# High halves of the normed rows written by ScalarE from the turned bank, in a fused two-layer cross-attention kernel

## What was changed

Four things. ScalarE writes `hT_hi` itself from the TURN bank (both chunks), and then `hT`; VectorE's two casts are gone, and its low halves wait for `hT`. In norms 1 and 2 ScalarE copies the AV bank into `x_sb`, and VectorE makes the rows from that copy. E(4) and E(0), and the first part of each MLP's fc1 (now three column blocks and not two), run all products that need only the high half before those that need the low half. The dummies are fewer: 4 and not 7 before E(4), 4 and 3 and not 7 and 5 after the turns of norms 2 and 3. Two table loads are moved besides: Gelu's to before `w_high(0, 2)`, Exp's to right after the first MLP.

```diff
-AHEAD, EARLY = 4, 2
+AHEAD, EARLY = 4, 3
-WARM_FOLD, WARM_LOGITS = 2, 7
-WARM_NORM, WARM_TURN = (9, 8), (7, 5)
+WARM_FOLD, WARM_LOGITS = 2, 4
+WARM_NORM, WARM_TURN = (9, 8), (4, 3)
...
+                if g % NG == 0:
+                    high(0); high(1); low(0)
+                else:
+                    high(0); low(0); high(1)
+                low(1).then_inc(sem("logit_mm"), 1)
...
-                for m in range(DC):
-                    for passes in (FC1_PASSES[:2], FC1_PASSES[2:]):
+                for passes in (FC1_PASSES[:2], FC1_PASSES[2:]):
+                    for m in range(DC):
                         for f in range(EARLY):
                             fc1(f, m, passes)
...
             def turned_norm(n):
                 act.wait_ge(sem("h_mm"), n + 1)
                 first = CONSTS["norm"][0] + n * 2 * DC
-                for m in range(DC):
-                    ins = A_(hT[:, m, :], ps[:, TURN, m * Q:(m + 1) * Q], ACT.Identity,
-                             scale=consts[:, first + m:first + m + 1], bias=consts[:, first + DC + m:first + DC + m + 1])
-                    ins.then_inc(sem("hT_done"), 1)
+                for dst, made in ((hT_hi, "hTh_done"), (hT, "hT_done")):
+                    for m in range(DC):
+                        A_(dst[:, m, :], ps[:, TURN, m * Q:(m + 1) * Q], ACT.Identity, scale=consts[:, first + m:first + m + 1],
+                           bias=consts[:, first + DC + m:first + DC + m + 1]).then_inc(sem(made), 1)
+
+            def sum_kept(n):
+
+                act.wait_ge(sem("stats_done"), QT * (n + 1))
+                A_(x_sb[:].rearrange("p t d -> p (t d)"), ps[:, AV, :], ACT.Copy).then_inc(sem("sum_kept"), 1)
...
-            bqk_high(4); pt_hi(3); kv_out(5); vw_hi(4); bqk_high(5); wk_hi(5); turned_norm(1)
+            bqk_high(4); pt_hi(3); kv_out(5); sum_kept(1); vw_hi(4); bqk_high(5); wk_hi(5); turned_norm(1)
...
-            pt_hi(5); w_high(0, 0); pt_hi(6); exp(7); w_high(0, 1); vw_hi(7); pt_hi(7); w_high(0, 2); w_high(0, 3)
+            pt_hi(5); w_high(0, 0); pt_hi(6); exp(7); w_high(0, 1); vw_hi(7); pt_hi(7)
+            A_(warm_act[:], ones[:, 0:1], ACT.Gelu)
+            w_high(0, 2); w_high(0, 3)
...
-            for part in range(len(W_PART)):
-                w_high(1, part)
+            w_high(1, 0); w_high(1, 1); w_high(1, 2); sum_kept(2); w_high(1, 3)
...
             mlp(0, ACT.Gelu)
+            A_(warm_act[:], ones[:, 0:1], ACT.Exp)
...
             q_stacked(0); k_stacked(0, 1)
-            A_(warm_act[:], ones[:, 0:1], ACT.Exp)
             q_stacked(1); k_stacked(1, 0); k_stacked(1, 1)
...
             def norm_rows(n):
                 dve.wait_ge(sem("rstd_done"), n + 1)
                 wait(dve, "h_mm", n)
+                if 0 < n < NORMS - 1:
+                    dve.wait_ge(sem("sum_kept"), n)
                 for qt in range(QT):
                     if n < NORMS - 1:
-                        ins = V.tensor_scalar(z_sb[:, qt, :], norm_source[n][:, qt, :], meanvar[:, qt, 0:1], rstd[:, qt, :],
+                        ins = V.tensor_scalar(z_sb[:, qt, :], x_sb[:, qt, :], meanvar[:, qt, 0:1], rstd[:, qt, :],
                                               ALU.subtract, ALU.mult)
...
             def norm_halves(n):
                 for m in range(DC):
                     dve.wait_ge(sem("hT_done"), DC * n + m + 1)
-                    V.tensor_copy(hT_hi[:, m, :], hT[:, m, :]).then_inc(sem("hTh_done"), 1)
-                    dve.wait_ge(sem("hTh_done"), DC * n + m + 1)
                     V.tensor_tensor(hT_lo[:, m, :], hT[:, m, :], hT_hi[:, m, :].bitcast(F32), ALU.subtract
                                     ).then_inc(sem("hTl_done"), 1)
```

More of the change, by code:

```diff
@@ L530, in E, with high @@
                 wait(pe, "sub_done", g)
-                for qt in range(QT):
+                def high(qt):
                     rows = slice(qt * P, (qt + 1) * P)
@@ L537, in E, with low @@
                         mm(ps[:, LOG + qt, 0:GC], ones_r[:], b[:, g % NG, :], False, False)
+                def low(qt):
                     pe.wait_ge(sem("hTl_done"), DC * (g // NG + 1))
                     for m in range(DC):
-                        ins = mm(ps[:, LOG + qt, 0:GC], hT_lo[:, m, rows], WK_hi[:, g % NG, m, :], False, m == DC - 1)
-                ins.then_inc(sem("logit_mm"), 1)
+                        ins = mm(ps[:, LOG + qt, 0:GC], hT_lo[:, m, qt * P:(qt + 1) * P], WK_hi[:, g % NG, m, :], False, m == DC - 1)
+                    return ins
+                if g % NG == 0:
[3 more added lines that the diff above has]
+                low(1).then_inc(sem("logit_mm"), 1)
             def Ft(g):
```

## The program it belongs to

```python
def _forward(x, xf_1, xf_2, ...):              # per core: x is 256 x 256, the context 64 x 256
    h = _layer_norm(x, ln1_scale, ln1_offset)
    x = x + _cross_attention(h, xf_1, ...)     # 16 heads of 128
    h = _layer_norm(x, ln2_scale, ln2_offset)
    x = x + _cross_attention(h, xf_2, ...)
    h = _layer_norm(x, ln_mlp_scale, ln_mlp_offset)
    h = gelu(h @ w_fc1 + b_fc1) @ w_fc2 + b_fc2      # 256 -> 1024 -> 256
    return x + h

# then one more attention block: the 256 rows attend to [context, rows], 16 heads of 16,
out = rmsnorm(attn_out, postnorm_w)
out = gelu(out @ mlp_w1 + mlp_b1) @ mlp_w2 + mlp_b2
return out + residual
```

## Where the time went without the edit

| | |
|---|---|
| time, median of 3 runs | 168.73 us (168.17 to 172.0) |
| the profiled execution, its own time | 168.59 us |
| its span, slowest core | 166.7 us (cores 165.7 to 166.7) |
| granted TensorE clock, mean by core | 0.997 to 1.0 |
| busy: PE / VectorE / ScalarE / GpSimd | 155.5 / 107.2 / 80.6 / 83.8 us |
| ScalarE copy of a 128x512 bank into `pT_hi` (as the page has it) | 596 ns |
| ScalarE table load before the first Gelu, at 97.82 us | 1.28 us |
| one dummy product's share of the pace at norm 1 (7 in about 1.5 us) | 0.22 us |

### Its profile

One profiled execution on the slowest core, in us unless ns is written; L12 is line 12 of the kernel. 1 busy time (PEld: TensorE's weight loads), 2 busy tenths in 40 slices (PEclk: granted clock), 3 DMA queues, 4 the chain that ended last, 5 costly groups with the idle time before them and its releaser, 6 DMA issues. The chain is left out here.

```text
span 166.7 us, 3074 instructions; the slowest of 8 cores (165.7 to 166.7 us)
## 1 busy us (share of the span) xinstructions
PE 155.5 (93%) x1166; PEld 122.0 (73%) x1166; DVE 107.2 (64%) x209; ACT 80.6 (48%) x147; POOL 83.8 (50%) x97
## 2 busy tenths in 40 slices
PE   6899889999999999999798999979998999989993
PEld 2368568889797757789787479859986675746992
DVE  0451574766784687897997796556988865315841
ACT  3042423434252250382468679934888668363520
POOL 4140088969982399859979395043998000010000
PEclk9999999999999999999999999999999999999999
DMA  3899999999999507999500000000000000000001
GB/s 59 261 317 332 314 337 369 321 338 334 356 310 296 199 0 228 259 291 409 206 0 0 0 0 4 0 0 0 4 0 0 2 4 0 0 0 0 4 0 63
DMA packets 6641, 23.42 MB, mean 140 GB/s; under 512 B 739, under 2 KB 1763, under 8 KB 5988
## 3 DMA queue, kind: packets, MB, share of 16 engines
q1 hardware_dynamic: 6628, 23.24, 43.0%
HBM read 22.98 MB, written 0.26 MB: 139 GB/s over the span
## 5 line engine op out<-in xcount | busy, mean ns | idle before, releaser
L380 POOL TENSOR_TENSOR rowc<-rowc,bvw 128x256 f32<-128x256 f32 x32 | 24.9, 777 | 2.5
L346 POOL TENSOR_TENSOR rstd<-vareps,mhalf 128x2 f32<-128x2 f32 x4 | 2.8, 703 | 32.5 <-DVE vareps L1254 20.4
L456 PE MATMUL ps<-ring,ctxT 128*64 128x256 f32 x128 | 16.0, 387 | 0.9 <-DMA ring<-in_wgroups 0.9
L456 PE MATMUL ps<-warm 128*128 128x512 bf16 x54 | 15.4, 437 | 1.3 <-POOL warm L333 1.3
L456 PEld LDWEIGHTS ps<-kT,ring 128*128 128x128 f32 x128 | 14.9, 192 | 2.1 <-issue 2.1
L456 PE MATMUL ps<-kT,ring 128*128 128x65 f32 x128 | 15.4, 273 | 1.0 <-issue 0.8
L374 POOL TENSOR_TENSOR bvw<-ring,consts 128x1024 f32<-128x1024 f32 x8 | 16.1, 2009 | 0.4
L354 POOL TENSOR_TENSOR w_lo<-ring,w_hi 128x2048 fp32r<-128x2048 f32 x3 | 14.3, 4755 | 0.8 <-ACT w_hi L918 0.6
L1226 DVE TENSOR_REDUCE mx<-ps 128x2 f32<-128x640 f32 x16 | 13.0, 824 | 1.8 <-PE ps L456 1.4
L456 PEld LDWEIGHTS ps<-ring,ctxT 128*64 128x64 f32 x128 | 8.5, 136 | 5.9 <-issue 1.7
L456 PEld LDWEIGHTS ps<-warm 128*128 128x128 bf16 x54 | 5.7, 110 | 9.0 <-issue 4.2
(11 more groups left out here) (174 smaller groups left out, 428.0 us busy)
## 6 DMA issues: line engine op xcount, KB each, us to landing
ring<-in_wgroups SPq DMA_DIRECT2D x32, 512.0 KB, 15.2
ring<-in_wmlp SPq DMA_DIRECT2D x4, 1024.0 KB, 10.6
l1w<-in_l1w SPq DMA_DIRECT2D x1, 1024.0 KB, 14.4
rows_bc<-in_rows SPq DMA_DIRECT2D x4, 128.0 KB, 11.9
x_sb<-in_x SPq DMA_DIRECT2D x1, 256.0 KB, 4.3
out<-out_sb SPq DMA_DIRECT2D x2, 128.0 KB, 1.8
consts<-in_consts SPq DMA_DIRECT2D x1, 99.0 KB, 7.5
ctxT<-in_ctxT SPq DMA_DIRECT2D x1, 64.0 KB, 2.2
```

The source lines that it names most:

```text
L346: nc.gpsimd.tensor_tensor(rstd[:], vareps[:], mhalf[:].unsqueeze(1).broadcast_to([P, QT, 1]), ALU.pow).then_inc(sem("rstd_done"), 1)
L380: nc.gpsimd.tensor_tensor(rowc[:, g // NG], rowc[:, g // NG], bvw[:, h], ALU.add).then_inc(sem("rowc_done"), 1)
L456: return pe.matmul(o, w, r, start=start, stop=stop, **k)
```

## Timing with the edit

Faster: a run takes 1.1% less time than it did.

The kernel after takes 167.03 us (median of 4 runs, 166.78 to 167.28), against 169.07 us for the kernel before in the same comparison; the ratio is 0.9892, with a 95% interval of 0.9864 to 0.992. The ratio compares fast runs only and leaves out one run of the kernel before that the chip took in a slower state (172.0 us). By the ratio the kernel after takes about 1.8 us less. The profiled execution took 167.28 us, its slowest core 165.5 us (cores 164.5 to 165.5) at a granted TensorE clock of 0.999 to 1.0 (0.997 to 1.0 before).

A forecast was written before the change was run, and what follows sets the result against it. Bound by a serial chain over four engines around each norm, with TensorE and VectorE nearly full between norms. 0.45 + 0.1 + 0.4, about 1.0 us off some 168.5, gives 167.5 us, range 166.5 to 168.7.

The forecast's parts named there:

- Norm 1: E(4) at about 61.95 instead of 62.80: Norm 1, logits of group 4: TensorE starts them when its dummies end, three fewer at 0.22 each; their end 1.0 to 1.2 us earlier.
- About 0.9 us of this was to survive until group 7: Between norm 1 and norm 2: of the 1.0 to 1.2 us gained at E(4), about 0.9 still there at group 7.
- Norm 2: most of the gain is given back: Norm 2: ScalarE's copy, behind its fifth weight piece and the table load, lets the rows end near 95.8, as before.
- the early high halves were to help by 0.4 us more: Norm 2, behind the rows: early high halves bring the first Gelu to about 99.0 and not 99.46, some 0.4 us.
- Moving the Gelu load was to bring nothing by itself: Norm 2: the old load hid behind fc1, idle after it 0.36, so moving it alone gains nothing.
- Moving Exp's load: 0.1 us: After the first MLP: Exp's table load sat in a gap, so moving it gains 0.1 us.
- Norm 3: fc1 of the last MLP 0.4 us sooner: Norm 3: fc1 starts when the dummies end, near 151.75 and not 152.21, 0.4 us off a tail that TensorE fills.
- The strongest way to the other side: Groups 5 to 7 lose norm 1's shift, the copy holds norm 2's rows by 0.9, first Gelu 0.4 later: about 168.9 us.

## Review

### Why the prediction was right, and where a step of it missed

The main cause of the measured 1.8 us is norm 1, in two parts of like size. E(4), the first logits of layer 2 (group 4), starts 1.02 us earlier, since ScalarE writes the high halves and three dummies fewer stand in front of it. And that shift turns round the order of two instructions 18 us later: VectorE's softmax weights of group 6 now start 0.04 us ahead of GpSimd's 1.9 us multiply and not 0.02 us behind it, and take 0.69 us and not 2.42. TensorE's turn (transposition) of the softmax weights of group 7, the last one ahead of norm 2, came 2.27 us earlier in all. The shift that survives norm 2 is 1.36 us, and norm 3 adds 0.4.

The predicted time, 167.5 us with a range of 166.5 to 168.7, held the measured 167.03, and the direction was right. Part of that nearness is luck. The sum was 1.0 us and 1.8 were measured, and the sum was taken off 168.5 us, while the ratio puts the kernel before at about 168.85 (167.03 / 0.9892); with that as its start the same sum gives 167.9. The 1.1 us by which two instructions changed their order were in no term of it. Step by step:

- **Norm 1: E(4) at about 61.95 instead of 62.80, its end 1.0 to 1.2 us earlier.** Measured 61.78, and VectorE's maximum of those logits, which waits for their end, starts 1.16 us earlier (64.09 and not 65.25). Right.
- **About 0.9 us of this was to survive until group 7.** This is the term that was mis-sized: 2.27 us arrived. It took the stretch between the norms for a chain that hands a shift on unchanged or loses some of it. The 2.42 us row of the weights was in the trace of before, with GpSimd's 1.90 us multiply starting 0.02 us ahead of it. With a GpSimd memset of 0.42 us put into the kernel before, and nothing else, the weights took 0.69 us, the turn of group 7 came 1.11 us earlier and the kernel took 168.28 us against 169.13 (ratio 0.9964, 0.992 to 1.0007: the time alone does not settle it, the trace does). With three more dummies in the kernel after, GpSimd was first again, and the turn came 1.71 us later: 0.64 for the dummies, 1.07 for the lost order.
- **Why the order turned.** The traces offer a reading that no run isolates: between the two kernels VectorE's chain moved by 1.18 us, but GpSimd's only by 1.12, because its bias product of group 6 came so early that it had to wait for GpSimd's own adds (it starts at 70.05 where the keys are ready at 69.1). Those 0.06 us are the whole margin by the printed starts. With seven dummies, where the order was the old one, the two starts moved by 0.56 and 0.57 us. Such margins are no rule by themselves: with a VectorE memset of 0.11 us ahead of the weights in the kernel after, GpSimd's multiply started 0.02 to 0.06 us ahead of them on seven cores, and the weights still took 0.63 us.
- **Norm 2: most of the gain is given back, since the copy stands behind ScalarE's weight pieces and the table load.** The mechanism is right and the amount too high. The forecast had the rows start at 94.9 (its own terms give 95.7 less 0.9, which is 94.8) with the root ready 0.9 us earlier than before, and so a hold of about 1 us. The same terms from the measured start, 86.6 + 1.5 + 4.8 + 0.6, give 93.5, and the copy did end at 93.36, 0.4 us after the root. Of the 2.27 us, 0.5 were lost ahead of that, where VectorE's low weights piece ends 1.1 us after GpSimd's 4.6 us subtraction and the statistics stand behind it (91.00 against 92.77, so 1.77 left), and 0.5 to the copy. The forecast had no term for the first of these. Without the copy in this norm the first Gelu came 0.63 us earlier. With seven dummies ahead of E(4), and so only 0.57 us gained at the turn, norm 2 took back all but 0.03.
- **Behind the rows the early high halves were to help by 0.4 us more.** They gave about 0.1: from the start of the rows to the first Gelu it was 4.70 us before and 4.61 after. The rows from the SBUF copy took 1.11 us and not 1.00, and the first Gelu waits 0.54 us for TensorE, which now works through the high products of three column blocks before the first block is complete.
- **Moving the Gelu load was to bring nothing by itself.** Wrong once the turn is earlier. With the load back in its old place the first Gelu came 0.36 us later: the load had hidden with 0.36 us to spare before, and the shorter wait no longer covers it.
- **Moving Exp's load: 0.1 us.** Nothing that shows: the shift is 1.36 us at the first Gelu and 1.38 at the rows of norm 3 (148.37 and not 149.75).
- **Norm 3: fc1 of the last MLP 0.4 us sooner.** From the start of the rows to fc1 it was 2.46 us before and 2.07 after. Right.

The strongest way to the other side was a shift lost in VectorE's and GpSimd's queues of groups 5 to 7, for a time of about 168.9 us. Those queues were the right place to look, but in the kernel after they added to the shift. With seven dummies, all else as in the kernel after, the old order held, the first Gelu came at the old time within 0.03 us, and the kernel took 168.54 us, ratio 0.9977.

### What to carry to other kernels

Look for rows of the same instruction with very different lengths (here 0.69 and 2.42 us) and see what another engine started just before: where VectorE and GpSimd meet within hundredths of a microsecond, a shift far upstream can decide who waits, and its worth there is then the shift plus or minus the wait for a whole instruction, less what the next queue takes back (of 1.11 us, 0.65 were left at the last MLP). A pair like that can be ordered on purpose, by putting the engine that has slack clearly behind: 0.2 us were enough here. When a copy is added to spare an engine, ask which queue it joins and what stands in front of it there.

### What the hardware showed that I had not expected

- The outcome of the near-tie was the same on all 8 cores in each kernel, with margins of 0.02 to 0.07 us. But it does not follow the printed starts: in the kernel before, a lead of 0.02 to 0.06 us for GpSimd made the weights take 2.4 us, and with a small VectorE memset ahead of the weights in the kernel after, the same lead left them at 0.63 us.
- Rows made from an SBUF copy are not always faster than from PSUM. Two of them took 0.74 us in the run with seven dummies, where GpSimd was between two copies as they started (94.86; one ended at 94.90, the next began at 95.03), against 1.00 from PSUM. In norm 2 of the kernel after, GpSimd's copies had started at 93.07, and they took 1.11; in norm 1 they took 1.02. The section "Who interferes with whom" of the Trainium skill's "SBUF — State Buffer" counts this VectorE operation among those that can take the shared port; the rows from PSUM, with GpSimd's copy running beside them in the kernel before, took 1.00 and in the run without the copy 0.99.
- A small instruction may delay nothing: a GpSimd memset of 0.15 us between two adds left the next multiply where it was (21.21 us after the start of ScalarE's pass over the turned bank, 21.22 without the memset).
